# A two-layer decoder with routed experts: turned rows kept earlier, drained steps in halves, owners in the drain, and the last layer's routing split eight and eight

**Profiler page.** The page is one execution under the profiler, slowest core; times in us unless marked ns, Lnnn a source line. Parts: engine busy times, 40 slices in busy tenths (PEclk is TensorE's granted clock), DMA queues, the critical chain, the costliest instruction groups (busy, mean ns, idle before and its releaser), DMA issues.

```text
span 852.2 us, 16125 instructions
## 1 busy us (share of the span) xinstructions
PE 691.3 (81%) x4188; PEld 537.6 (63%) x4188; DVE 601.7 (71%) x1671; ACT 572.6 (67%) x2374; POOL 344.0 (40%) x609
## 2 busy tenths in 40 slices
PE   4999999997876957998899999899968788599300
PEld 2667777665665856676666777666756577499300
DVE  3687888887555536687888989988898765244463
ACT  2898878875333535797899999999858744366200
POOL 1123323335365376845532222222217607554383
PEclk9999999999686979999999999999998998799755
DMA  3596000000113443600000000000001214345221
GB/s 100 204 365 200 1 2 1 2 1 23 45 63 110 127 135 94 273 1 2 2 1 2 1 2 1 2 1 2 2 1 35 68 51 123 110 132 147 61 67 40
DMA packets 44417, 55.32 MB, mean 65 GB/s; under 512 B 4068, under 2 KB 39780, under 8 KB 43688
## 3 DMA queue, kind: packets, MB, share of 16 engines
q1 hardware_dynamic: 38104, 40.16, 14.9%
q0 software_dynamic: 5792, 13.41, 5.0%
q10 hardware_dynamic: 432, 0.73, 0.3%
HBM read 38.00 MB, written 28.41 MB: 78 GB/s over the span
## 4 chain that ended last, share of the span: by engine, by line
PE 41%; DVE 15%; POOL 14%; ACT 12%; issue 10%; DMA 4%; DVEq 2%; ACTq 0%; POOLq 0%; SPq 0%
PE bank L553 10%; ACT probs L685 7%; PE bank L579 6%; PE bank L1260 5%; PE bank L560 5%; PE bank L1268 5%; POOL slot_x L1217 5%; DVE neg_max L716 3%; POOL once L1543 3%; ACT probsT_hi L655 2%; POOL slot_b L1368 2%; PE bank L551 2%; PE bank L1252 2%; DVE probsT_lo L722 1%; DVE qg L748 1%
## 5 line engine op out<-in xcount | busy, mean ns | idle before, releaser
L685 ACT ACTIVATE probs<-bank,neg_max 128x128 f32<-128x128 f32 x768 | 272.8, 371 | 64.7 <-DVE neg_max L716 61.5
L553 PE MATMUL bank<-kj,qg 128*128 128x512 f32 x384 | 200.0, 603 | 0.0
L716 DVE TENSOR_REDUCE neg_max<-bank 128x4 f32<-128x512 f32 x192 | 131.8, 687 | 51.5 <-PE bank L553 45.2
L685 ACT ACTIVATION_READ_ACCUMULATOR probs<-bank,neg_max 128x1 f32 x768 | 160.4, 209 | 0.0
L722 DVE TENSOR_TENSOR probsT_lo<-bank,probsT_hi 128x512 fp32r<-128x512 f32 x192 | 131.4, 684 | 17.4 <-ACT probsT_hi L655 16.2
L805 POOL TENSOR_TENSOR v_pad<-v_f,zero_row 128x64 fp32r<-128x64 f32 x96 | 30.4, 338 | 265.7 <-DVE v_f L757 265.7
L579 PE MATMUL bank<-probsT_hi,v_pad 128*128 128x256 f32 x384 | 110.8, 370 | 25.0 <-ACT once L1031 17.5
L1310 ACT ACTIVATE hidT<-bank,wq_buf 128x128 f32<-128x128 f32 x276 | 86.3, 365 | 58.3 <-PE bank L1260 58.0
L560 PE MATMUL bank<-front,probs 128*128 128x128 f32 x768 | 118.9, 278 | 7.6 <-ACT probs L685 6.7
L655 ACT ACTIVATE probsT_hi<-bank 128x512 fp32r<-128x512 f32 x192 | 117.7, 613 | 5.4 <-PE bank L560 5.4
L579 PEld LDWEIGHTS bank<-probsT_hi,v_pad 128*128 128x128 f32 x384 | 63.4, 195 | 68.9 <-issue 40.4
(11 more groups left out here) (204 smaller groups left out, 1167.9 us busy)
## 6 DMA issues: line engine op xcount, KB each, us to landing
slot_x<-in_zeros SPq DMA_DIRECT2D x2, 2816.0 KB, 40.4
pack<-in_pack SPq DMA_DIRECT2D x1, 5136.0 KB, 17.6
xq<-slot_x SPq DMA_DIRECT2D x19, 256.0 KB
slot_y<-eo SPq DMA_DIRECT2D x19, 256.0 KB
pack<-in_pack SPq DMA_DIRECT2D x1, 2568.0 KB, 19.7
slot_x<-in_empty SPq DMA_DIRECT2D x2, 1056.0 KB, 27.4
xq<-slot_x SPq DMA_DIRECT2D x7, 264.0 KB, 3.2
xq<-slot_b SPq DMA_DIRECT2D x7, 256.0 KB, 3.5
```

Source lines behind the costliest of these rows:

```text
L553: nc.tensor.matmul(bank[slot(g, 2)][:], qg[:, par, g, :], kj[:, par].rearrange("p a b -> p (a b)"), start=not layer.causal, stop=True).the ...
L685: ins = nc.scalar.activation(probs[:, g, j, :], bank[slot(g, 2)][:, j * 128:(j + 1) * 128], ACT.Exp, bias=neg_max[:, g, j:j + 1], accum_ou ...
L716: nc.vector.reduce_max(neg_max[:, g, :], sc, AX, negate=True).then_inc(p.max, 1)
```

**Starting point.**

| | before |
|---|---|
| timed runs, us | 858.98 median (855.2, 858.98, 860.38) |
| profiled execution, us | 854.37, its span 852.2 |
| busy, share of span | PE 81%, DVE 71%, ACT 67%, POOL 40% |
| 200 to 280 us (expert layer 0, drained steps beside) | PE busy 56.9 of 80, granted clock 0.77 |
| 520 to 600 us (cross-attention) | PE busy 74.0, ACT 75.6, DVE 71.3 of 80 |
| 678 to 743 us (last layer, first part) | PE busy 45.7 of 65 |
| 743 to 797 us (last layer, second part) | PE busy 53.0 of 54 |
| 797 to 852 us (gather, sum, store) | PE 0, DVE 26.9, POOL 33.2 of 55 |
| idle PE ahead of the value matmuls (L579) that ACT's copy of the turned rows (L1031) ended | 17.5 us over the kernel |

**Computes.**

```python
x = _layernorm(x + _L0_attn_ref(x, ...))        # causal self-attention
x = _layernorm(x + _L0_xattn_ref(x, ctx_768, ...))  # cosine similarity
x = _layernorm(x + _L0_ffn_ref(x, ...))         # 8 experts, top 2 in sequence
x = _layernorm(x + _L1_attn_ref(x, ...))        # causal self-attention
x = _layernorm(x + _L1_xattn_ref(x, ctx_768, ...))  # cross-attention
x = _layernorm(x + _L1_ffn_ref(x, ...))         # 16 experts, top 3

def _L0_ffn_ref(...):
    boost = x
    for i in range(2):
        eo = _selected_expert(boost, topk_idx[:, :, i], W1, b1, W2, b2)
        outs.append(eo)
        boost = boost + 0.5 * eo          # the second expert sees the first one's output
    return _layer_norm(x + sum(topk_vals[i] * outs[i]), ln_gamma, ln_beta)

def _L1_ffn_ref(...):
    raw_gate = softmax(x @ gate)
    gate_topk = top_3_mask * raw_gate / max(sum, EPS)
    hidden = relu(x @ W1[e] + b1[e])
    return sum_e gate_topk[e] * (hidden @ W2[e] + b2[e])
```

**Patch.** In both attention pipelines ACT keeps the turned rows at the end of the third quarter (g = 2) and no longer in the fourth. POOL's attention step yields twice (i, 0) and (i, 1), so that a drained step can be taken in halves: it yields 14 halves beside tiles 0 to 13 of the first expert run in place of 6 whole steps beside the odd tiles. Layer 0's routing chain begins and advances some quarters earlier. In the middle of the kernel `outer0_act` of the first group moves from behind all tiles of moe0 into them, its statistics come one tile earlier, and POOL fetches the second group's rows between the small operations of the first group and not ahead of them. The last layer is split 8 and 8: 39 and 39 tiles for 36 and 42, 24 and 24 sends for 21 and 27. `LOGGED`, which counts from the split, goes from 43 to 44, and all that hangs on it (the first part's picks, prefix, slots and sends) comes one attention step later, with 8 of the first part's 24 sends in step 47 and 5 in step 48 (before: 4 of 21 in step 47 and none behind). Of the first part's slots chain 9 links run in step 45, 2 at (48, 0), and the rest (the owners among them) beside tiles 4 and 6 or while they are drained. The second part's picks run all at tile 8 and 9 links of its slots at tile 9 (before: picks over tiles 8 to 10, slots from tile 11).

```diff
--- before.py
+++ after.py
@@ -15,7 +15,7 @@
 TOP = 3
 SLOT = 128
 SPLIT_0 = ((0, 7), (7, 16))
-SPLIT_1 = ((0, 7), (7, 16))
+SPLIT_1 = ((0, 8), (8, 16))
 GROUPS_0 = ((0, 0, 4), (0, 4, 7), (1, 7, 10), (1, 10, 13), (1, 13, 16))
 PARTS = 2
 
@@ -656,8 +656,6 @@
                                              bank[2 + slot(g2, 2)][:], ACT.Copy).then_inc(p.probsT, 1)
                     if g == 1 and p is first:
                         cosine_item_act(act, gates0, i, par)
-                    if g == 3:
-                        (cosine_act if p is first else logits_act)(act, p, i, par)
                     if g == 0 and live(p, i + 1):
                         act.wait_ge(p.turned, i + 2)
                         need(act, p.qkv, i)
@@ -686,6 +684,8 @@
                                                        ACT.Exp, bias=neg_max[:, g, j:j + 1],
                                                        accum_out=den[:, par, HU * g + j:HU * g + j + 1])
                         ins.then_inc(p.exp, 1)
+                    if g == 2:
+                        (cosine_act if p is first else logits_act)(act, p, i, par)
 
                     beside(i, g)
                     yield i, g
@@ -811,6 +811,7 @@
                                                       padded(1 - par, side, 0), ALU.subtract)
                     ins.then_inc(p.v_parts, 1)
                 beside(i, 1)
+                yield i, 0
                 if p is first:
                     cosine_rstd_pool(pool, gates0, i)
                 if live(p, i - 2):
@@ -819,7 +820,7 @@
                                             ALU.pow).then_inc(p.rstd, 1)
 
                 beside(i, 2)
-                yield i
+                yield i, 1
 
             for i in p.steps(1):
                 yield from step(i, i % 2)
@@ -1456,12 +1457,12 @@
             ins.then_inc(p.chain, 1)
             pool.wait_ge(p.chain, p.links)
 
-        def fetch0_pool(pool, group, run):
+        def fetch0_pool(pool, group, run, which):
 
             for k in range(2):
                 pool.wait_ge(moe0.stored[k], moe0.stores_done(run)[k])
             r = group.route
-            for b in range(group.n):
+            for b in which:
                 nc.gpsimd.indirect_dma_start(
                     fetched0[:, group.lo + b, :], None, r.slot_b[0:R0 * SLOT, :],
                     bass.IndirectOffsetOnAxis(ap=r.slot_i[:, 1, group.at + b:group.at + b + 1], axis=0)
@@ -1609,10 +1610,10 @@
         X0, X1 = B, 3 * B
         logged0 = [(gates0.read, r.lo + r.nb) for r in routes0]
         logged1 = [(gates1.kept, gates1.done(2 * B + r.lo + r.nb + 3)) for r in routes1]
-        stats_at = {(14, 3): (1, 0), (16, 2): (1, 1), (18, 1): (2, 0), (20, 1): (2, 1), (20, 3): (3, 0),
+        stats_at = {(15, 0): (1, 0), (16, 3): (1, 1), (18, 1): (2, 0), (20, 1): (2, 1), (20, 3): (3, 0),
                     (22, 1): (3, 1), (23, 1): (4, 0), (25, 1): (4, 1)}
-        inner_at = {(15, 2): 1, (19, 1): 2, (21, 1): 3, (24, 0): 4}
-        outer_at = {(17, 2): 1, (21, 2): 2, (23, 2): 3, (26, 2): 4}
+        inner_at = {(15, 3): 1, (19, 1): 2, (21, 1): 3, (24, 0): 4}
+        outer_at = {(18, 0): 1, (21, 2): 2, (23, 2): 3, (26, 2): 4}
 
         block = ctx.enter_context(nc.Block())
 
@@ -1670,7 +1671,7 @@
                     some(attention, 2)
                 if t == 1:
                     pe.wait_ge(gates1.kept, gates1.done(X1))
-                if t == 11:
+                if t == 9:
                     pe.wait_ge(later.y, X1)
                     prefix_pe(pe, routes1[1], bank[7])
 
@@ -1703,8 +1704,10 @@
                 if t == r1A.starts_at:
                     soft_act(act, routes0[1])
                     peaks_act(act, routes0[1])
-                if t == r1B.starts_at + 9:
+                if t == r1B.starts_at + 7:
                     inner0_act(act, fusing, groups[0])
+                if t == r1B.starts_at + 14:
+                    outer0_act(act, fusing, groups[0])
 
             def beside1(i, g):
                 if (i, g) in inner_at:
@@ -1721,13 +1724,12 @@
                     some(attention, 2)
                 if t == 9:
                     soft_act(act, routes1[1])
-                if t == 11:
+                if t == 10:
                     peaks_act(act, routes1[1])
 
             attention = attention_act(act, first, beside0)
             until(attention, (X0, 1))
             tiles_act(act, moe0, beside_tiles0)
-            outer0_act(act, fusing, groups[0])
             attention = attention_act(act, later, beside1)
             until(attention, (X1, 1))
             tiles_act(act, moe1, beside_tiles1)
@@ -1767,10 +1769,11 @@
                     dve.wait_ge(s_late, LATE)
                     nc.vector.tensor_copy(earlier[:], earlier_f)
                     chain["picks"] = picks_dve(dve, routes0[0], rank0, logged0[0])
-                if i == 14 and g in (1, 2):
+                if i == 14 and g in (0, 1):
                     go("picks", 6)
-                if (i, g) == (15, 0):
+                if (i, g) == (14, 3):
                     chain["slots"] = route0_dve(dve, routes0[0], bank[6])
+                    go("slots", 5)
                 if i == 15:
                     go("slots", 5)
 
@@ -1782,9 +1785,9 @@
                     go("picks", 20)
                     chain["slots"] = route0_dve(dve, routes0[1], bank[7])
                     go("slots", 20)
-                if t == r1B.starts_at + 5:
+                if t == r1B.starts_at + 4:
                     stats0_dve(dve, fusing, groups[0], 0)
-                if t == r1B.starts_at + 12:
+                if t == r1B.starts_at + 11:
                     stats0_dve(dve, fusing, groups[0], 1)
 
             def beside1(i, g):
@@ -1797,20 +1800,24 @@
                     go("picks", 6)
                 if (i, g) == (LOGGED + 1, 0):
                     chain["slots"] = route1_dve(dve, routes1[0], bank[4 + (LOGGED + 1) % 2])
-                if i == LOGGED + 1:
-                    go("slots", 5)
+                if i == LOGGED + 1 and g < 2:
+                    go("slots", (5, 4)[g])
+                if (i, g) == (X1, 0):
+                    go("slots", 2)
 
             def beside_tiles1(t):
                 if t < 8:
                     some(attention, 2)
+                if t in (4, 6):
+                    go("slots", 2)
                 if t == 8:
                     chain["picks"] = picks_dve(dve, routes1[1], rank1, logged1[1])
-                if 8 <= t < 11:
-                    go("picks", 6)
-                if t == 11:
+                    go("picks", 20)
+                if t == 9:
                     chain["slots"] = route1_dve(dve, routes1[1], bank[7])
-                if 11 <= t < 15:
-                    go("slots", 5)
+                    go("slots", 9)
+                if 10 <= t < 14:
+                    go("slots", 3)
 
             attention = attention_dve(dve, first, beside0)
             until(attention, (X0, 1))
@@ -1850,31 +1857,30 @@
             def beside_backs(t):
                 if t == 0:
                     some(attention, 2)
-                if t % 2 == 1 and t <= 11:
+                if t <= 13:
                     some(attention, 1)
 
             sends_1 = [(k, b) for k in range(TOP) for b in range(routes1[0].nb)]
             send_at, begun = {}, 0
             for at, count in (((LOGGED + 1, 1), 2), ((LOGGED + 1, 2), 3), ((LOGGED + 2, 0), 2), ((LOGGED + 2, 1), 2),
-                              ((LOGGED + 2, 2), 2), ((LOGGED + 3, 0), 2), ((LOGGED + 3, 1), 2), ((LOGGED + 3, 2), 2),
-                              ((LOGGED + 4, 0), 4)):
+                              ((LOGGED + 2, 2), 2), ((LOGGED + 3, 0), 2), ((LOGGED + 3, 1), 3), ((LOGGED + 3, 2), 3),
+                              ((LOGGED + 4, 0), 5)):
                 send_at[at] = sends_1[begun:begun + count]
                 begun += count
             assert begun == len(sends_1)
 
             def beside1(i, late):
-                if (i, late) == (14, 2):
+                if (i, late) == (15, 0):
+                    fetch0_pool(pool, groups[2], r1B, range(3))
+                if (i, late) == (15, 1):
                     spread0_pool(pool, fusing, groups[1], 0)
-                if (i, late) == (15, 0):
-                    fetch0_pool(pool, groups[2], r1B)
-                if (i, late) == (15, 2):
+                if (i, late) == (16, 1):
                     full0_pool(pool, fusing, groups[1])
-                if (i, late) == (16, 0):
-                    fetch0_pool(pool, groups[3], r1B)
-                if (i, late) == (16, 2):
+                    fetch0_pool(pool, groups[3], r1B, range(3))
+                if (i, late) == (17, 0):
                     spread0_pool(pool, fusing, groups[1], 1)
-                if (i, late) == (17, 0):
-                    fetch0_pool(pool, groups[4], r1B)
+                if (i, late) == (18, 0):
+                    fetch0_pool(pool, groups[4], r1B, range(3))
```

(17 more changed lines are left out.)

**Estimate beforehand.** The prediction priced a sequence of stages with different limits, POOL's sends bounding the last layer's second part. Gains of 1 us (end), 3 and 4 (middle) and 2 (turned rows) summed to 10 us: 849 us, range 840 to 861.

**Effect.** The edit saved 1.3% of the run time.

| | before | after |
|---|---|---|
| timed runs, us | 858.35 median (855.2 to 860.38, 4 runs) | 845.93 median (844.64 to 847.3, 4 runs) |
| profiled execution, us | 854.37, span 852.2 | 846.2, span 844.4 |

The medians differ by 12.4 us. The ratio of the times is 0.9872 with a 95% interval of 0.9849 to 0.9894: 1.3% faster, which is 11 us of 858 (9 to 13 us). The profiled execution of before stands 4 us under the median of its kernel and that of after does not, so the two traces differ by only 7.8 us. The trace of after has, besides, 2.6 us more up to the second attention step, whose first exponential starts at 29.30 us, and at 26.67 us in the trace of before. The traces are therefore read by stages, from points inside the kernel.

What follows compares the result with a forecast made beforehand.

Steps and rivals of the forecast that it cites:

- The sum: Whole kernel: the end 1 us, halves 3, earlier sum and `outer0` 4, turned rows 2, together 10 us gained.
- Turned rows: Attention on ACT: keeping them earlier removes part of PE's 17.5 us of waits, but ACT is nearly full: 2 us.
- The middle: Around layer 0's experts: POOL waits 16.6 us in scatters, 4.5 us for statistics; 3 us and 4 us gained.
- the halves: Middle of the kernel: POOL's drained steps taken in halves give 3 us of the pause that follows its scatter waits.
- the earlier sum and `outer0`: Entry of the second pipeline: the sum and `outer0` done earlier give 4 us.
- The end: Last layer split evenly: shorter second part against later first-part sends, worth 1 us.
- 15 us gone: Last layer's second part: fewer sends 3.8 us, tiles 3.4, gathers with one power 4.8, compressed picks and slots about 3.
- 14 us back: Last layer's first part: sends end some 11.5 us later with PE unfilled, three more tiles 3.8 us; about 14 us.
- The way to the other side: Last layer: sends also wait for attention steps, DVE blocks tiles, rows 16 us late: 862 us; slower by over 1% 0.12.

**Why the time fell, and why the forecast held in total but not in its terms.**

The main cause of the measured 12.4 us is the order on ACT. With the turned rows kept early as the only edit the kernel took 849.7 us for 857.04 us; with that edit alone taken out of the changed kernel it took 858.24 us, 0.2% slower than the kernel before. In the cross-attention steps that also turn rows for the last routing, PE's value matmuls waited for ACT's small copy of the turned rows, and that copy stood behind a 0.6 us copy of probabilities. Moved ahead of it, PE's wait fell from 0.87 to 0.38 us in such a step, and the step fell by the same half microsecond, from 9.81 to 9.30 us. In the run with this edit alone the first pipeline was 4.9 us ahead at step 14, the kernel was 7.2 us ahead at step 43, and 10.0 us ahead at its last exponential. For the first pipeline the account by waits is not complete: the trace names 2.9 us of waits ahead of the value matmuls between 20 and 185 us before, and 0.4 us with the new order. What made up the rest of the 4.9 us there is not shown.

**The sum.** The forecast was 849 us with 10 us gained; 845.93 us was measured. The direction held, and the total held by luck: a term of 7 us that measured nothing was made up by one of 2 us that measured 7.3 us, and by about 4 us that the edits gave only together, which the forecast did not have. The terms were these.

**Turned rows, forecast 2 us, because ACT was nearly full and had to do the same work.** The wait that the edit removes was named rightly; the size was off, with 7.3 us alone, and so was the reason for it. PE's 17.5 us of waits on this copy were a part of the cycle of every step that has the copy, since PE, ACT and DVE take turns on the same score tile. A fuller ACT did not matter: with this edit alone its busy time from 540 to 600 us rose from 56.1 to 58.2 us once PE waited less. What a late small copy costs is read from the wait that it ends, not from the free time of its engine.

**The middle, forecast 7 us (3 for the halves, 4 for the earlier sum and `outer0`).** This step failed. The middle is all that the change does around layer 0's experts. Alone it took 856.99 us for 857.04 us, and with the middle left out the changed kernel took 845.85 us for 845.93 us; each ratio is known to about 2 us to either side. Two readings were wrong. First, POOL's 16.6 us of waits at the scatters were taken for a cost of whole drained steps standing ahead; 13.5 us of them are one wait for DVE's rows, and the sum rose to 27.1 us after the change in a kernel that was faster. Second, what the stage gained did not get out of it. The second run of the first part of layer 0 had its first tile quad 8.7 us earlier after the change (255.28 for 264.02 us); the order on ACT alone gave 5.8 of them (258.27 us) and the middle alone 1.8 (262.18 us). At step 16 only 1.7 of the 8.7 us were left. From that quad to step 16 the middle made the way longer: 84.6 us with it alone for 79.8 us before, and 86.8 us after for 81.9 us with the order on ACT alone. ACT takes the statistics of the second group ahead of the step's exponentials, and POOL now issues three fetches of the third group ahead of those statistics:

```profile
334.39 1.00 POOL L1466 DMA_INDIRECT once<-slot_b,r_slot_i  x1 [0.26 <-issue]
335.70 0.94 POOL L1466 DMA_INDIRECT once<-slot_b,r_slot_i  x1 [0.30 <-issue]
336.95 0.95 POOL L1466 DMA_INDIRECT once<-slot_b,r_slot_i  x1 [0.31 <-issue]
...
339.57 0.88 POOL L1504 TENSOR_TENSOR grs<-gve,minus_half 128x3 f32<-128x3 f32 x1
340.53 0.19 POOL L1505 TENSOR_TENSOR shift<-minus_mu,grs 128x3 f32<-128x3 f32 x1
```

ACT waited 9.0 to 9.2 us for `shift` in the four traces that have the middle, and 3.8 or 3.9 us in the four that have not. That this wait is where the lost microseconds went is read from the traces; no run moved the fetches alone. The traces do not settle differences of some 2 us here: from step 14 to step 16 two kernels with the same code in this stretch (the order on ACT alone, and that with the split) took 163.4 and 165.7 us.

**The end, forecast 1 us: 15 us gone, 14 us back.** This sum does not come out of its own terms: 11.5 us of later sends and 3.8 us of tiles are 15.3 us back and not 14, and the same three tiles are priced at 3.8 us there and at 3.4 us among the gains. By its terms the end was worth about nothing. With the split alone 0.8 us were measured, and the opposed terms were both there. PE waited 11.4 us for the first part's rows (0.6 us before), and the first quad came 12.3 us later after the last exponential, where the forecast had 11.5 us of later sends. In return the way from the first to the second part was 1.7 us shorter (forecast 3.0), the second part 5.1 us (forecast 3.4) and the gathers 2.5 us (forecast 4.8). What the forecast missed is that the edits are not independent. The order on ACT was worth 0.8% alone (ratio 0.9924, interval 0.9893 to 0.9956) and 1.5% where split and middle stood too (858.24 to 845.93 us, 0.9872 over 1.0021; by an estimate from the two intervals 0.983 to 0.988), which the intervals do not bridge. Where only the split stood it was worth 1.2% (0.9867 over 0.9987), and this interval, 0.985 to 0.991 by the same estimate, just overlaps. In the traces, one execution each, counted from step 43 to the end of the span, the split cost 2.7 us without the turned rows (240.3 for 237.7 us) and gained 4.3 us with them (235.0 for 239.3 us). The two steps that carry the first part's picks and slots took 30.2 us in the split kernel without the turned rows, and 27.4 us with them, a gain of 2.8 us; in the uneven split they took 30.7 and 29.3 us, a gain of 1.4 us. And in the kernel with the turned rows alone the first quad stood at a lower clock, 0.66 granted on average between 665 and 680 us, where the kernel before had 1.00: its first to second quad took 6.3 us for 4.2 us, and 2.6 of its 9.2 us were lost again by the second part. Kernels with the even split have a first quad of 6.3 us with the turned rows and without them, so there the new order loses nothing by it. Busy times of PE, PEld, DVE, ACT and POOL, then the granted clock, before and then with the turned rows alone:

```profile
665.00:680.00 15.00, 12.03 (x77) 9.10 (x76) 11.39 (x30) 11.65 (x49) 9.37 (x13) 1.00 0.28 85
```

```profile
665.00:680.00 15.00, 11.90 (x60) 9.85 (x59) 7.18 (x28) 5.71 (x19) 2.35 (x5) 0.66 0.19 58
```

PE's first and second quad, before and then with the turned rows alone:

```profile
678.14 0.66 PE L1252 MATMUL bank<-front,xq 128*128 128x128 f32 x4 [0.61 <-DMA xq<-slot_x]
...
682.33 0.60 PE L1252 MATMUL bank<-front,xq 128*128 128x128 f32 x4
```

```profile
668.97 1.12 PE L1252 MATMUL bank<-front,xq 128*128 128x128 f32 x4 [0.63 <-DMA xq<-slot_x]
...
675.24 1.06 PE L1252 MATMUL bank<-front,xq 128*128 128x128 f32 x4
```

A granted clock of 1.00 is the level of 2.4 GHz, and 0.66 a mean of stretches at 2.4 and at 1.2 GHz. The Trainium skill, page "TensorE: Matmul & The Clock Gate", section "What's actually happening", says that a gate sets the array's clock to one of two rates by how busy the PE has recently been. The row with 0.66 shows such a fall: in the kernel with the turned rows alone PE was busy for 4.33 of 6 us from 660 to 666 us, and the granted clock was 0.50 from 668 to 676 us. No run isolates what set it off just there.

**The way to the other side**, as the forecast had it, was that the first part's rows arrive 16 us late and DVE holds up the tiles. The rows did come 13.3 us after PE was free, and with eight of the 24 sends left out the changed kernel took 832.29 us, with a span 11.2 us shorter; this is the greatest cost of the change that a run shows. It did not turn the sign, because the attention ended 10.3 us earlier and the second part and the gathers were shorter.

**What to carry to other kernels.**

Where several engines take turns on the same tile, look for the small copy that another engine waits for in every step and put it ahead of a long one in its engine's order: here half a microsecond a step for an unchanged amount of work. Read a long wait by its longest single piece before it is called a cost; here 13.5 us in a sum of 16.6 us were one wait, and a sum of 27.1 us stood in the faster kernel. And when a stage that was sped up has a fixed order behind it, follow the gain across its exit: price the first wait of the next stage on every engine, as small work that was moved to make room can stand in front of it.

**What the runs showed of the hardware that was not expected.**

- POOL issues one indirect DMA of 128 rows every 1.26 to 1.27 us (0.96 us busy and 0.30 us between), and the last rows of a part land 2.2 to 3.4 us after the last one is issued (second part: 2.22 us before, 2.28 us after, 3.43 us with eight of the first part's sends left out). The Trainium skill, page "Perfetto Trace Analysis", section "DMA Instruction — SWDGE (GPSIMD)", says that the end of such an instruction in a profile is the end of descriptor generation and not of the transfer; the trace agrees: after the change the last send was issued at 740.03 us and was over for POOL after 1.00 us, and its rows landed 2.28 us after the issue.
- The first attention step took from 9.0 to 11.9 us in the eight profiled executions: 9.40 us in the kernel before and 11.66 us with the split alone, which changes nothing there. A difference of 2 us between two spans may come from the first 30 us alone.
- A long wait is not needed for a slow first tile quad. After PE had waited 13.3 us for rows it took 6.3 us for 4.2 us (682.07 to 688.34 us, before 678.14 to 682.33 us), at a granted clock of 0.50 from 670 to 688 us. But with the order on ACT as the only edit it took 6.3 us after a wait of 0.6 us, at 0.50 from 668 to 676 us, and with eight sends left out 6.2 us after no wait at all, at 0.50 from 670 to 678 us. Before, the clock was 1.00 there. 0.50 is the level of 1.2 GHz.
